# Another interleaving of two graphs' steps on each engine

## The chip, the cores and the metric
One core of a Trainium2 chip. The metric is the device time of one execution in microseconds; lower is better. The core's engines are TensorE (PE, with its weight loads as PEld), VectorE (DVE), ScalarE (ACT), GpSimd (POOL) and SyncE (SP, which here issues the DMAs). Each runs its own instructions in order and waits for others by semaphores.

## What is computed
Sixteen graphs of 512 nodes with 256 features each, and a 512 x 512 adjacency. Every graph goes through four blocks, each of the form x = x + block(relu(layernorm(x)), adj):

```
block 0  two layers of graph attention: 4 heads of 128 (elu behind), then 1 head of 256
block 1  three layers: attention from two score columns, residual, layernorm,
         gelu(h @ W1 + b1) @ W2 + b2 with W1 256x1024, W2 1024x256, residual, layernorm
block 2  one attention like those, without weights
block 3  scores ha @ h.T masked by adj, softmax, @ h, elu
attention: e[i,j] = leaky_relu(a[i] + b[j]), masked by adj, softmax over the sources, @ values
```
The graphs are independent of one another.

## The kernel before
One core holds two graphs at a time, `UNITS = 2`: graph 0 and graph 1, each with its own buffers and four PSUM banks of its own (`ring`). There are 16 / 2 = 8 turns. The work on one graph is a list of 92 steps that `steps_of` writes down once for all engines, for example `("max", 3)` or `("up", (1, 2))`. Each engine's program goes over steps and for each issues what is its own; for many steps an engine has nothing to do.

One attention n (0 to 3 the heads, 4 the second layer, 5 to 7 in block 1, 8 in block 2) takes these steps:

- max: PE writes two columns as rows into two banks (L694, `arow`, `brow`); DVE adds the mask to the first and takes the maximum (L1001, four times), then three or four small operations (L1006 to L1009) give the shift. ACT makes the leaky scores from the second (L601, four operations), POOL adds the mask to them (L506, four).
- weights: PE writes the shift as a row (L694, from `cols`), DVE subtracts it (L1017, four), ACT takes exp (L611, four).
- gather: PE multiplies the weights with the values (L786, L707), DVE scales the results (L1048, L1038).
- elu: ACT exp (L615), DVE (L1060), for the heads.

The others: mask (DVE L934 to L941, PE L720, ACT), moments (DVE L951 to L953, then POOL L480 to L483, a power in three operations), norm and scaled (ACT L560, L569; POOL L513 and L514 for scaled), turn (PE transposes L701, ACT copies L546), proj1, proj2 (PE, ACT), score (DVE L968 or L980), up and down (the two products of the feed-forward part, L707, four steps each a layer; ACT L546 reads up, DVE L1068 reads down), resid (DVE), dotproj, dotscore, dotturn, dotout (block 3; DVE L1109 to L1115 and ACT L631 are dotscore's, PE L701 from Z dotturn's).

In what order an engine takes the two graphs' steps is written out by hand in `ORDER`, a string of 184 digits for each engine: each digit says of which graph the next step is. `BEHIND` says how many of graph 1's last steps stand over to the next turn. `turn_of` makes one turn's list from both:

```
    at = [0, n - BEHIND[engine]]
    for u in map(int, ORDER[engine]):
        name, k = STEPS[at[u] % n]
        turn.append((name, u, k, -1 if u and at[u] < n else 0))
        at[u] += 1
```
Each engine runs its turn once before a hardware loop without the steps that stand over (`first_of`), seven times in the loop (`Fori(1, TURNS)`), and then those that stand over (`last_of`). Waits are on counts that follow from the step and the turn, so they hold in any order that doesn't block itself. SP has no such string: in its loop it waits for `summed` of a graph, loads that graph's next features and adjacency, waits for `out` and stores.

Of the kernel before, what the change touches and what calls it, by code (L numbers as in the profile page):

```python
# [20 lines left out]
ACT = mybir.ActivationFunctionType  # L21
# [18 lines left out]
def steps_of():  # L40
# [11 lines left out]
    for l in range(LAYERS):  # L52
# [6 lines left out]
        if l < LAYERS - 1:  # L59
# [7 lines left out]

STEPS = steps_of()

BEHIND = {"PE": 2, "DVE": 1, "ACT": 1, "POOL": 24}  # L70
ORDER = {
    "PE": ("10001000110010100110011010101110101001010100110011000101010110000101001010101100010110101001"
           "01101001111010110011000110001010100101101110101011000110101000011010100101101010111101011111"),
    "DVE": ("00101001001010010100110111001100101010011010011100100010100100011111001100010000100001101110"
            "11101001110101100000001011101100111001110111010011001010001001010000110101111011011110011111"),
    "ACT": ("00001001010011000110110010101100110111001100100011011000001001010100011010111100001011010110"
            "10010111010101001101000110001011010011110110100011101000110001110101010001100111101101110111"),
    "POOL": ("11111011111111111110100011110011110100011011001010001101011000010011011010001011110011010011"
             "10101011110100001001000110101101000101110000101011110010010010101000110101010000010000000000"),
}  # L80


def turn_of(engine):

    n = len(STEPS)
    at = [0, n - BEHIND[engine]]
    turn = []
# [4 lines that stand above are left out]
    assert at == [n, 2 * n - BEHIND[engine]], (at, n)  # L92
    return turn
# [1081 lines left out]
```

## Time and profile before

| | us |
|---|---|
| median of 3 runs | 3689.94 (3688.07 to 3693.58) |
| the profiled execution | 3685.24 |
| its span, first to last instruction | 3683.5 |
| PE busy | 3227.3 (88%) |
| DVE busy | 2240.7 (61%) |
| ACT busy | 1776.3 (48%) |
| POOL busy | 1333.8 (36%) |
| mean granted TensorE clock | 0.953 |

Busy time is the time in which an engine executes; an engine that waits for a semaphore is idle, and the profile names what it inferred as the releaser. Where it names none it says "issue". The ends of matmuls are modelled, so that two of them overlap by 0.16 us in the rows when PE goes on without a pause.

### The profile page before, as it was taken

Reading aid. Unit: us, or ns where it says so; the run is one execution under the profiler, and the core shown is the slowest. Engines: PE = TensorE matmul, PEld = TensorE weight load, DVE = VectorE, ACT = ScalarE, POOL = GpSimd, SP = SyncE. Lnnn points to the kernel's source line nnn. Section 1 sums busy time; section 2 is a strip of 40 time slices with the busy share of each in tenths; the row PEclk is TensorE's granted clock in tenths of the full one; section 3 lists DMA queues with packets and bytes.
Section 4 is the critical chain, followed back from the end, with each engine's and each line's share of the span. In section 5 each row is a group of like instructions: output and inputs, shape, how many; then the busy total and the mean of one; then the engine's idle time right before and its main releaser. Section 6 shows DMA issues by size and latency. Waiting matters only on the chain.

```text
span 3683.5 us, 50834 instructions
## 1 busy us (share of the span) xinstructions
PE 3227.3 (88%) x14552; PEld 2410.8 (65%) x14552; DVE 2240.7 (61%) x7509; ACT 1776.3 (48%) x3015; POOL 1333.8 (36%) x1280
## 2 busy tenths in 40 slices
PE   6899888998889987899888998889988899888997
PEld 4667666676666666666666666666666666666665
DVE  6754676546765467654676555855558555586555
ACT  4554455443554435544365443654436444364543
POOL 4343242442424424344243441424414244143431
PEclk8999989999899999999989999999999999999999
DMA  5000000001000010000100000000000000000000
GB/s 170 1 1 1 18 29 1 1 1 40 9 1 1 1 41 7 1 1 9 33 7 1 1 18 24 7 1 1 18 25 7 1 1 18 25 7 1 1 1 12
DMA packets 34967, 49.84 MB, mean 14 GB/s; under 512 B 2128, under 2 KB 24400, under 8 KB 34640
## 3 DMA queue, kind: packets, MB, share of 16 engines
q1 hardware_dynamic: 34640, 46.03, 3.9%
q8 instruction: 138, 2.26, 0.3%
q14 instruction: 189, 1.55, 0.1%
HBM read 37.64 MB, written 8.39 MB: 12 GB/s over the span
## 4 chain that ended last, share of the span: by engine, by line
issue 35%; PE 29%; DVE 16%; POOL 15%; ACT 3%; DVEq 1%; POOLq 0%; DMA 0%; SPq 0%; ACTq 0%
PE ring L707 19%; POOL Z L506 5%; PE ring L786 5%; DVE junk L1001 4%; POOL HX L513 3%; DVE Z L1017 2%; POOL norm_c L482 2%; DVE junk L968 2%; POOL HX L514 2%; PE ring L822 2%; PE ring L701 1%; PE ring L694 1%; ACT Z L611 1%; DVE cols L1009 1%; DVE G L1060 1%
## 5 line engine op out<-in xcount | busy, mean ns | idle before, releaser
L707 PE MATMUL ring<-HT,FW 128*128 128x512 f32 x1536 | 680.0, 594 | 20.3 <-ACT HT L546 18.8
L480 POOL TENSOR_TENSOR norm_c<-mv,c_eps 128x4 f32<-128x4 f32 x160 | 39.7, 248 | 1370.4 <-DVE norm_c L953 1368.9
L506 POOL TENSOR_TENSOR Z<-Z,MN 128x512 f32<-128x512 f32 x320 | 364.7, 1170 | 440.7 <-ACT Z L601 440.5
L707 PEld LDWEIGHTS ring<-HT,FW 128*128 128x128 f32 x1536 | 285.5, 190 | 341.4 <-issue 333.5
L611 ACT ACTIVATE Z<-Z,ab 128x512 f32<-128x512 f32 x576 | 370.6, 711 | 269.8 <-DVE Z L1017 269.7
L1017 DVE TENSOR_TENSOR Z<-Z,ring 128x512 f32<-128x512 f32 x576 | 358.1, 681 | 93.1 <-PE ring L694 80.4
L601 ACT ACTIVATE Z<-ring,ab 128x512 f32<-128x512 f32 x576 | 346.9, 689 | 104.6 <-PE ring L694 104.6
L506 POOL TENSOR_TENSOR Z<-Z,MT 128x512 f32<-128x512 f32 x256 | 287.6, 1155 | 289.2 <-ACT Z L601 289.2
L707 PE MATMUL ring<-FW,V 128*128 128x256 f32 x1536 | 370.0, 384 | 1.3 <-issue 1.3
L707 PE MATMUL ring<-FW,G 128*128 128x256 f32 x1536 | 363.0, 379 | 0.0
L1048 DVE RECIPROCAL rden<-ring 128x1 f32<-128x1 f32 x576 | 88.1, 162 | 408.8 <-PE ring L786 249.4
L786 PE MATMUL ring<-HX,Z 128*128 128x257 f32 x1280 | 316.6, 403 | 15.2 <-ACT Z L611 15.2
L707 PEld LDWEIGHTS ring<-FW,G 128*128 128x128 f32 x1536 | 292.3, 190 | 40.0
L707 PEld LDWEIGHTS ring<-FW,V 128*128 128x128 f32 x1536 | 290.8, 193 | 41.3 <-issue 3.0
L786 PEld LDWEIGHTS ring<-HX,Z 128*128 128x128 f32 x1280 | 258.5, 204 | 74.4 <-ACT Z L611 22.6
L569 ACT ACTIVATE Z<-Z,norm_c 128x256 f32<-128x256 f32 x192 | 99.5, 588 | 409.7 <-POOL norm_c L483 409.7
L707 PE MATMUL ring<-HX,Z 128*128 128x257 f32 x1280 | 291.5, 380 | 0.0
L694 PE MATMUL ring<-ident,cols 128*128 128x128 f32 x576 | 101.7, 304 | 208.4 <-DVE cols L1009 203.3
L1068 DVE TENSOR_TENSOR Z<-ring,HX 128x256 f32<-128x256 f32 x192 | 81.0, 422 | 332.2 <-PE ring L707 331.7
L707 PEld LDWEIGHTS ring<-HX,Z 128*128 128x128 f32 x1280 | 242.9, 190 | 35.5
L1001 DVE CUSTOM_DVE_ANT_0 junk<-ring,MT 128x512 bf16<-128x512 f32 x320 | 201.7, 686 | 72.4 <-issue 53.2
L694 PEld LDWEIGHTS ring<-ident,cols 128*128 128x128 f32 x576 | 67.5, 148 | 253.9 <-issue 181.1
(144 smaller groups left out, 5665.9 us busy)
## 6 DMA issues: line engine op xcount, KB each, us to landing
Z<-in_adj SPq DMA_DIRECT2D x16, 1024.0 KB, 7.0
V<-in_x SPq DMA_DIRECT2D x16, 512.0 KB, 4.0
out<-Z SPq DMA_DIRECT2D x16, 512.0 KB, 3.1
FW<-in_L_gnn_W SPq DMA_DIRECT2D x6, 1024.0 KB, 10.8
W<-in_L_gnn_W SPq DMA_DIRECT2D x2, 512.0 KB, 8.3
s_row<-in_L_gnn_attn_w SPq DMA_DIRECT2D x6, 128.0 KB, 10.2
fb2row<-in_L_gnn_b SPq DMA_DIRECT2D x1, 384.0 KB, 5.5
g1row<-in_L_gnn_g SPq DMA_DIRECT2D x1, 384.0 KB, 6.0
```

The source lines that it names most:

```text
L506: pool.tensor_tensor(z[:, t, :], z[:, t, :], masks(u, n)[0][:, t, :], ALU.add).then_inc(S["masked"][u], 1)
L513: link(pool.tensor_tensor(HX[u][:, :, 0:D], z, over_nodes(gain[:, l, :]), ALU.mult))
L569: ins = act.activation(dst, src, ACT.Identity, bias=norm_c[u][:, 3, t:t + 1], scale=norm_c[u][:, 1, t:t + 1])
L601: act.activation(weights(u, n)[:, t, :], bank(u, key)[:, :], ACT.Relu, bias=a_cols(u, n)[:, t:t + 1]).then_inc(S["leaky"][u] if t < T - 1 ...
L611: act.activation(z, z, ACT.Exp, bias=a_flat(u, n)[:, t:t + 1]).then_inc(S["exp"][u], 1)
L694: ins = pe.transpose(b[:, t * P:(t + 1) * P], col[:, t:t + 1].broadcast_to([P, P]), ident[:, :])
L707: ins = pe.matmul(b[:, 0:width], lhs(k), rhs(k), start=(k == 0), stop=(k == chunks - 1))
L786: ins = pe.matmul(into[t][:, 0:width], z[:, s, t * P:(t + 1) * P], values(u, n, s), start=(s == 0), stop=(s == T - 1))
L1001: ins = dve.tensor_tensor_reduce(junk[u][:, t, :], bank(u, key)[:, :], masks(u, n)[1][:, t, :], 1.0, -3e38, ALU.add, ALU.max, c[:, 0, t:t ...
L1017: dve.tensor_tensor(z[:, t, :], z[:, t, :], bank(u, key)[:, :], ALU.subtract).then_inc(S["shifted"][u] if t < T - 1 else freed(u, key), 1)
L1048: at[t] = take(dve.reciprocal(rden[u][:, t:t + 1], bank(u, key)[:, width:width + 1]))
L1068: dve.tensor_tensor(R2(u, t), bank(u, key)[:, 0:D], HX[u][:, t, 0:D], ALU.add).then_inc(freed(u, key), 1)
```

## The change
Only the four strings and the four counts change. Steps, instructions, waits, buffers and SP's program stay.

```
-BEHIND = {"PE": 2, "DVE": 1, "ACT": 1, "POOL": 24}
+BEHIND = {"PE": 5, "DVE": 4, "ACT": 3, "POOL": 0}
 ORDER = {
-    "PE": ("10001000110010100110011010101110101001010100110011000101010110000101001010101100010110101001"
-           "01101001111010110011000110001010100101101110101011000110101000011010100101101010111101011111"),
-    "DVE": ("00101001001010010100110111001100101010011010011100100010100100011111001100010000100001101110"
-            "11101001110101100000001011101100111001110111010011001010001001010000110101111011011110011111"),
-    "ACT": ("00001001010011000110110010101100110111001100100011011000001001010100011010111100001011010110"
-            "10010111010101001101000110001011010011110110100011101000110001110101010001100111101101110111"),
-    "POOL": ("11111011111111111110100011110011110100011011001010001101011000010011011010001011110011010011"
-             "10101011110100001001000110101101000101110000101011110010010010101000110101010000010000000000"),
+    "PE": ("11110010001000110010011011011001001001001100111101010100101010011000110010101001110001101010"
+           "11010111010010010101011001001001101010010110110100101010110111000010010101100011010111101011"),
+    "DVE": ("11010001101010000101100101100001010101110100110111001100010100011010010110110110001010001100"
+            "01110101010111001100010001010010011111110111011010100000111000000100110011101011011011101011"),
+    "ACT": ("11000010100101010010101010010000111100111101010110010011001010010010101011001001101011010101"
+            "01101001100101001101000101010110100010110101011001100110101001011001111010000110110111011101"),
+    "POOL": ("00010000111100010010000001111100000111001011110010010101011110001110000110110010011001001111"
+             "01111110010010100001001100001010100111101001111000001101000000101011110110100111001111111111"),
 }
```
Written out, with the graph in brackets and only the steps in which the engine has work. PE in the first attention layer, before and after:

```
before  turn0 proj1 max0(0) mask(1) weights0 max1 gather0(0) turn0(1) weights1 max2(0) proj1 max0(1)
        gather1(0) weights0 max1(1) weights2(0) gather0(1) max3(0) weights1 max2 gather1(1) gather2(0)
        weights2(1) weights3(0) max3(1) gather3(0) gather2(1) turn1(0) weights3(1) proj2 max4(0)
        gather3(1) weights4 gather4(0)
after   turn0 proj1(0) mask(1) max0 weights0 max1 gather0 weights1(0) turn0(1) max2(0) proj1 max0(1)
        gather1(0) weights0 max1(1) weights2(0) gather0 weights1(1) max3(0) max2(1) gather2 weights3
        gather3(0) gather1(1) turn1(0) weights2 max3(1) proj2 max4(0) gather2 weights3(1) weights4(0)
        gather3(1) gather4(0)
```
PE in the second feed-forward layer of block 1:

```
before  down0 down1 down2(1) turn2(0) down3(1) up0 up1(0) max6(1) up2(0) weights6(1) up3(0) gather6(1)
        down0 down1(0) turn2(1) down2 down3(0) up0 up1(1) max7(0) up2(1) weights7(0) up3(1) gather7(0)
after   down2 down3(1) turn2 up0(0) max6(1) up1 up2(0) weights6(1) up3(0) gather6(1)
        down0 down1(0) turn2(1) down2 down3(0) up0 up1(1) max7(0) up2 up3(1) weights7(0) down0(1) gather7(0)
```
POOL, where it differs most:

```
before  max0(0) moments norm(1) max1 max2(0) ones max0 max1(1) max3(0) max2 max3(1)
        ... moments5 moments(0) scaled4(1) max8(0) ... next turn: xbeta moments5 moments max8(1)
after   max0(0) moments norm ones(1) max1(0) max0(1) max2 max3(0) max1 max2 max3(1)
        ... scaled4 xbeta(1) moments5 moments max8 moments(0) moments5 moments max8(1)
```
On ACT, max8(1) comes behind dotscore(0) instead of ahead of it, max4(0) behind weights3(1). On DVE, mask(0) comes between dotscore(1) and dotturn(1) of the turn before.

## Rows read from the trace of the kernel before
**Rows 1.** The page's line of busy times, with share and instructions.

```profile
PE 3227.3 (88%) x14552; PEld 2410.8 (65%) x14552; DVE 2240.7 (61%) x7509; ACT 1776.3 (48%) x3015; POOL 1333.8 (36%) x1280
```
**Rows 2.** Windows over four turns of the loop, 1090.99 to 2913.85, summed.

```profile
sum 1822.86, PE 1607.51 PEld 1201.47 DVE 1114.21 ACT 886.13 POOL 665.20; mean PE 401.88 PEld 300.37 DVE 278.55 ACT 221.53 POOL 166.30
```
**Rows 3.** The list of waits: total us, times, longest us.

```profile
PE ring L694 <- DVE cols L1009: 203.3, 92, 8.4
...
DVE Z L1017 <- POOL Z L506: 12.7, 29, 1.2
```
**Rows 4.** Timeline of PE from max6(1) to gather6(1): start, us, what, idle before.

```profile
1631.06 1.04 PE L694 MATMUL ring<-ident,ab 128*128 128x128 f32 x8
1631.93 3.60 PE L707 MATMUL ring<-HT,FW 128*128 128x512 f32 x8
1637.36 0.65 PE L694 MATMUL ring<-ident,cols 128*128 128x128 f32 x4 [1.83 <-DVE cols L1009]
...
1641.28 3.64 PE L786 MATMUL ring<-HX,Z 128*128 128x257 f32 x16
```
**Rows 5.** Timeline of PE: up after turn1(1), weights6(0), weights7(0).

```profile
1585.61 7.13 PE L707 MATMUL ring<-HT,FW 128*128 128x512 f32 x16 [1.18 <-ACT HT L546]
...
1598.63 0.65 PE L694 MATMUL ring<-ident,cols 128*128 128x128 f32 x4 [1.13 <-DVE cols L1009]
...
1675.74 0.65 PE L694 MATMUL ring<-ident,cols 128*128 128x128 f32 x4 [1.48 <-DVE cols L1009]
```
**Rows 6.** Timelines around max8(0): POOL's scaled4(1), DVE's score3(0), PE's max8(0).

```profile
1748.56 2.36 POOL L513 TENSOR_TENSOR HX<-Z,g1row 128x1024 f32<-128x1024 f32 x1
...
1751.13 2.39 DVE L968 CUSTOM_DVE_ANT_0 junk<-HX,s_row 128x256 bf16<-128x256 f32 x1
1753.45 0.08 DVE L968 DVE_READ_ACCUMULATOR2_ANT ab<- 128x1 f32 x1
1753.45 0.42 DVE L968 CUSTOM_DVE_ANT_0 junk<-HX,s_row 128x256 bf16<-128x256 f32 x1
...
1756.07 1.35 PE L694 MATMUL ring<-ident,ab 128*128 128x128 f32 x8 [2.49 <-DVE ab L973]
```
**Rows 7.** Timelines of DVE, POOL and PE at the two dotscores, weights8(1) and dotout(0).

```profile
1384.55 0.16 DVE L1115 SCALAR_TENSOR_TENSOR dmax<-dmax 128x4 f32<-128x4 f32 x1
...
1797.42 4.48 POOL L506 TENSOR_TENSOR Z<-Z,MT 128x512 f32<-128x512 f32 x4 [7.93 <-ACT Z L601]
...
1798.87 0.84 DVE L1113 TENSOR_SCALAR dmax<-dmax 128x4 f32<-128x4 f32 x1
...
1800.85 1.07 DVE L1115 SCALAR_TENSOR_TENSOR dmax<-dmax 128x4 f32<-128x4 f32 x1
...
1804.97 1.11 PE L694 MATMUL ring<-ident,cols 128*128 128x128 f32 x4 [8.35 <-DVE cols L1009]
...
1815.59 7.09 PE L707 MATMUL ring<-HX,G 128*128 128x256 f32 x32
```
**Rows 8.** Timelines of PE and DVE at the border of two turns.

```profile
1387.82 3.44 PE L701 MATMUL ring<-ident,Z 128*128 128x128 f32 x16 [4.44 <-ACT Z L631]
...
1391.20 1.23 DVE L934 TENSOR_SCALAR MN<-Z 128x2048 bf16<-128x2048 int32 x1 [3.31 <-issue]
...
1393.77 1.06 PE L720 MATMUL ring<-identb,MN 128*128 128x128 bf16 x16 [2.51 <-DVE MN L941]
```
**Rows 9.** Window over the first attention layer of one turn: busy us, instructions.

```profile
1414.58:1503.90 89.32, 71.74 (x474) 61.79 (x473) 75.83 (x217) 59.95 (x105) 44.97 (x41) 0.93 0.00 1
```
**Rows 10.** Timelines of that layer: DVE's first max, ACT, POOL, DVE's weights4(0).

```profile
1414.58 0.69 DVE L1001 CUSTOM_DVE_ANT_0 junk<-ring,MT 128x512 bf16<-128x512 f32 x1 [1.44 <-issue]
...
1421.26 2.56 ACT L611 ACTIVATE Z<-Z,ab 128x512 f32<-128x512 f32 x4 [2.00 <-DVE Z L1017]
1423.73 2.40 ACT L601 ACTIVATE Z<-ring,ab 128x512 f32<-128x512 f32 x4
...
1433.80 4.50 POOL L506 TENSOR_TENSOR Z<-Z,MN 128x512 f32<-128x512 f32 x4 [4.80 <-ACT Z L601]
...
1498.62 2.48 DVE L1017 TENSOR_TENSOR Z<-Z,ring 128x512 f32<-128x512 f32 x4 [0.84 <-PE ring L694]
```

## The prediction
> **What bounds the kernel now.** I read the busy line of the page first: PE is busy 88% of the span, DVE 61%, ACT 48%, POOL 36% [rows 1]. No engine is full, so the order of waits on PE sets the time. The windows over four whole turns of the loop, cut at PE's first up step, give 1822.86 us, so 455.7 a turn, with PE busy 401.9 and DVE only 278.6 [rows 2]. So a turn holds some 54 us in which PE does nothing, and an order can win no more than that. The list of waits names the owner of most: PE at the row transposes (L694) waits for the DVE chain that ends at L1009, 203 us in 92 waits [rows 3]. In what follows a step is called by its name, number and graph, as max6(1) for graph 1.
>
> The timeline of PE then gives the places. In the feed-forward layers every max step is followed by one 3.44 us step of the other graph, then weights, which needs the DVE result of max. DVE takes about 6 us for it, so PE idles 1.83, 1.13, 1.48 and 1.48 us [rows 4, 5] (the last, at 1714.12, has a row like the one before). Before max8(0) it idles 2.49 [rows 6], before weights8(1) 8.35 [rows 7], and at the border between two turns 4.44 and 2.51 [rows 8]. The rest is the first attention layer: 89.3 us in which PE is busy 71.7 and DVE 75.8 [rows 9].
>
> **What is not changed.** Each engine issues the same instructions; only their order moves, so busy times stay. SP's program is untouched (it waits for summed and out as before); the adjacency of the next turn lands long before it is used. From the two strings I wrote out, for each engine, the steps in which it has work, and compared them. On PE a step count that stands over moves only the place of the loop's border: the seven PE steps around it come in the same sequence before and after. I go through the turn, with the durations of the rows.
>
> **Feed-forward layers.** After the change max6(1), max7(0) and max7(1) have two 3.44 us steps behind them instead of one. From PE's start of max to its start of weights takes 1637.36 - 1631.06 = 6.3 us in the first case [rows 4] and less in the others, and 0.87 + 2 x 3.44 = 7.75 covers it: the idle times 1.83, 1.48 and 1.48 go. In the last two the step after weights is now down of the same graph as the ups, which needs ACT's reading of the last up: ACT has its pass of max between and ends about 0.5 us late, so 0.98 each stays won. At max6(0) the ups before it are now three, POOL's scaled1(0) is done by then and doesn't slow the DVE chain: the 1.13 goes. A turn step followed at once by its own up costs 1.18 for ACT's copy [rows 5]; turn1(1) gets a down step between, turn2(0) loses its own: nothing in sum. max5(1) keeps one step. Sum 1.83 + 2 x 0.98 + 1.1 = 4.9, say 5.0 us a turn. What is late next is the gather's wait for exp: POOL's mask pass takes 4.5 us and starts 0.8 after ACT's; that ends before the gather in each of the four by 1 us or more. turn2(0) and turn3(0) now come after two down steps (6.9 us) where the chain needs 6.5: hidden, but thinly.
>
> **max8(0).** Its wait is DVE's score3(0), in which one of eight 0.42 us products took 2.39, while POOL ran scaled4(1) [rows 6]. POOL's new order puts scaled4(1) and the xbeta sum right behind their inputs, ahead of graph 0's moments, and nothing else of POOL lies there. So 2.0 of the 2.49 us go. The Trainium skill, page "SBUF — State Buffer", section "Who interferes with whom", says why: a DVE instruction with two SBUF inputs and a GpSimd instruction that reads SBUF shut each other out for their whole length. By that rule the new place of scaled4(1), beside DVE operations of the gather with PSUM inputs, costs nothing.
>
> **weights8(1).** DVE's dotscore(0) ends in three small operations of 0.84 to 1.07 us (first and last shown); for graph 1 such a one takes 0.16 [rows 7]. The slow ones lie inside POOL's mask pass of max8(1) (1797.4 to 1801.9). ACT now takes dotscore(0) before max8(1), so that pass comes only after them: 2.5 us go, and 0.7 more because POOL's late xbeta sum of graph 1 no longer slows the DVE moments before. Then the pass itself stands later: ACT 1801.3 to 1803.7, POOL 1802.1 to 1806.6, exp done 1808.1, while the gather8(1) behind dotturn(0) starts at 1805.3 and takes its four parts 0.87 apart: it ends about 1812.5 where it ended 1815.8. So 3.2 us a turn.
>
> **The border of the turns.** DVE idles 3.31 us marked issue before mask0(0) [rows 8]: that is its loop's end. In the new order mask0(0) comes before dotturn(1), in DVE's wait for ACT, and the border lies between dotout(0) and dotproj(1), where DVE waits for PE anyway. PE's mask0(0) then follows dotturn(1) at once: 2.5 us go. Against it PE's own border moves from a wait of 4.44 us, which hid it, to the place between dotout(0) and turn4(1), where PE has no wait. No row shows PE's border bare. Bounds: nothing (it was hidden before), and DVE's 3.31. I take 1.0, nearer to nothing, because dotout's 32 matmuls (7.1 us) have no wait inside them behind which the border could not be read ahead. The skill, "Advanced Engine Details and Errata", section "Engine Queue Depths", gives TensorE a queue of 64 instructions; by that the border is read ahead wholly, and the sum would be 7 us less.
>
> **First attention layer.** Here the orders differ most: graph 0 is pushed ahead, graph 1 follows later. I walked it with: ACT pass of max 2.4, of weights 2.6 [rows 10], DVE 3.0 for max (4.7 beside a POOL pass), 2.5 for weights, 1.4 for gather, POOL pass 4.5 [rows 10]. Times count from the end of PE's dotscore(1), 1387.82 - 4.44 = 1383.4 in the rows [rows 8]. DVE starts max0(0) at 29.0 (before: 1414.58 - 1383.4 = 31.2 [rows 10]). POOL then has ones(1) queued ahead of its pass of max1(0), and that waits for ACT's norm0(1): pass at 42.8 to 47.3, and weights1(0) on DVE ends at 48.0. POOL takes max0(1) before max2(0): weights2(0) ends at 65.5. max3(0) comes before max1(1): gather3(0) is read at 87.7, with elu0, gather1, weights2 and max3 of graph 1 still to do, which fill DVE to about 99. Then ACT has weights3(1) ahead of max4(0), which makes POOL's pass of max4(0) late by 4.5: weights4(0) ends near 114.7; before, 1498.62 + 2.48 = 117.7 [rows 10]. So 3.0 us a turn, the 2.5 of the border's mask included: the reorder itself yields 0.5. Its bounds: DVE's idle in the window, 89.3 - 75.8 = 13.5, on the good side, and on the bad side the four queue swaps unhidden, 3.9 + 3 x 4.5 = 17.4. I take the walk.
>
> **The sum.** 5.0 + 2.0 + 3.2 = 10.2 in each of 8 turns, 81.6; 3.0 - 1.0 = 2.0 at each of 7 seams, 14. Together 95.6 off the profiled execution's 3685.2: 3589.6. The median of the three runs stands 4.7 above that execution: 3594.
>
> **Rivals.**
> First, the other side: the first layer turns bad. POOL and ACT are in order, and at four places a pass of graph 0 now waits behind one of graph 1. Where DVE has nothing else to do, each costs its 4.5 (one 3.9), 17.4 a turn: -81.6 + 7 x (17.4 - 2.5 + 1.0) = +30, 3720. It decides from 13.2 us lost a turn. For it: the walk itself meets all four, and hides them only with work of graph 1 that happens to be ready; against it: DVE waited for POOL at L1017 only 12.7 us in the whole span [rows 3], and it is busy 85% of this window. Chance 0.09. A weaker form, 6 us a turn lost instead of 0.5 won, gives 3594 + 46 = 3640: 0.16.
> Second, cover is not what limits the feed-forward steps: exp, later by the shifted ACT and POOL passes, holds the gathers by what weights no longer waits. Then the 5.0 are lost: 3634. For it: ACT's up steps stand ahead of its max pass. Against: 1 us of slack in each. Chance 0.12.
> Third, PE's border is bare, 3.3 us or more: 3594 + 16 = 3610, in the likeliest's own range (3575 to 3615).
> Fourth, the first layer wins more: with half of DVE's idle there, 6.7 instead of 0.5, 3594 - 43 = 3551. Chance 0.13.
> The likeliest 0.46, and 0.04 that all cancels.
>
> Some 0.2% (7 us) is what a measurement of this kernel can tell from no change. Range 3550 to 3655. Faster 0.87, same 0.04, slower 0.09.
>
> **What would show it.** The turn should measure 443 to 446 us. Right, if PE has no idle before weights6(1), weights7(0), weights7(1), the score3(0) products all take 0.42, and the three dmax operations of graph 0 fall to 0.17 us. The border: an idle of PE before turn4(1). The first layer: the time on DVE from max0(0) to the end of weights4(0), 86.5 before [rows 10], 85.7 by the walk. Wrong, if POOL passes of graph 0 are what ends DVE's idle at L1017 there for over 13 us a turn.

## The result and the profile after

| | before | after |
|---|---|---|
| median, us | 3689.01 (3685.42 to 3693.58, 4 runs) | 3576.37 (3572.01 to 3580.39, 4 runs) |
| the profiled execution | 3685.24 | 3572.01 |
| its span | 3683.5 | 3570.3 |
| PE busy | 3227.3 | 3191.4 |
| span less PE busy | 456.2 | 378.9 |
| mean granted TensorE clock | 0.953 | 0.963 |

The changed kernel takes 0.9694 of the time before (95% interval 0.9677 to 0.9711): 112.6 us less. The forecast was 95.6 less, at 3594 us.

The span fell by 113.2 us. PE's idle time (span less busy) fell by 77.3, and PE's busy time by 35.9 with the same 14552 matmuls. The forecast had only the first kind of gain, since it held that "busy times stay". The page's line, which answers to [rows 1]:

```profile
PE 3191.4 (89%) x14552; PEld 2391.6 (67%) x14552; DVE 2151.6 (60%) x7509; ACT 1786.7 (50%) x3015; POOL 1339.0 (38%) x1280
```

DVE fell by 89 us at the same count: by the start and end times in the traces 2331 of its operations lie beside one of POOL's, where it was 2816. The windows over four turns answer to [rows 2]: us, then busy time and instructions of PE, PEld, DVE, ACT and POOL, granted clock, DMA share, GB/s. First after, then before:

```profile
1060.81:2822.07 1761.26, 1586.29 (x7265) 1187.58 (x7265) 1068.35 (x3713) 891.22 (x1505) 667.35 (x632) 0.97 0.03 11
```

```profile
1090.99:2913.85 1822.86, 1607.51 (x7265) 1201.47 (x7265) 1114.21 (x3713) 886.13 (x1505) 665.20 (x633) 0.95 0.03 10
```

A turn is 440.3 us where it was 455.7. PE is busy 396.6 of it (401.9 before), so 43.7 are idle (53.8): 10.1 of the 15.4 us won per turn are waits, 5.3 are matmuls that ran faster. The list of waits answers to [rows 3] (total us, times, longest us):

```profile
DVE Z L1017 <- POOL Z L506: 142.0, 186, 3.4
PE ring L694 <- DVE cols L1009: 139.5, 56, 5.3
```

The wait of PE for the DVE chain fell from 203.3 to 139.5 us, and from 92 occurrences to 56. DVE itself now waits longer for POOL's mask passes, 142 us instead of 12.7.

**The feed-forward layers.** These rows are PE's timeline in the same stretches as [rows 4 to 6]: weights6(1), then weights7(0) with the down and the gather behind it, weights7(1) with its down, max8(0), weights8(0).

```profile
1584.52 7.03 PE L707 MATMUL ring<-HT,FW 128*128 128x512 f32 x16
1591.38 0.60 PE L694 MATMUL ring<-ident,cols 128*128 128x128 f32 x4
...
1631.51 0.60 PE L694 MATMUL ring<-ident,cols 128*128 128x128 f32 x4
1632.72 1.99 PE L707 MATMUL ring<-FW,V 128*128 128x256 f32 x8 [0.61 <-ACT G L546]
...
1636.27 3.64 PE L786 MATMUL ring<-HX,Z 128*128 128x257 f32 x16
...
1669.07 0.60 PE L694 MATMUL ring<-ident,cols 128*128 128x128 f32 x4
1670.32 1.99 PE L707 MATMUL ring<-FW,V 128*128 128x256 f32 x8 [0.65 <-ACT G L546]
...
1707.12 1.08 PE L694 MATMUL ring<-ident,ab 128*128 128x128 f32 x8 [1.16 <-DVE ab L973]
...
1712.54 0.65 PE L694 MATMUL ring<-ident,cols 128*128 128x128 f32 x4 [0.88 <-DVE cols L1009]
```

Behind two up steps (7.03 us) the weights row has no idle before it. The down steps behind weights7(0) and weights7(1) wait 0.61 and 0.65 for ACT's reading of the last up, against 0.5 forecast. weights6(0) has no idle either, but a down step stands behind it too and waits 0.61, which the forecast had left out. The gathers behind them have no idle (1636.27 is one), so the second rival, in which exp holds the gathers, did not come true.

**weights8(1) and the border.** PE's timeline, answering to [rows 7, 8]: max8(1) and weights8(1), then dotout(0), the new place of PE's border and graph 1's dotproj, then dotturn(1), mask(0), dotout(1) and turn0(0).

```profile
1746.04 1.04 PE L694 MATMUL ring<-ident,ab 128*128 128x128 f32 x8
1752.35 1.01 PE L694 MATMUL ring<-ident,cols 128*128 128x128 f32 x4 [5.27 <-DVE cols L1009]
...
1763.31 7.08 PE L707 MATMUL ring<-HX,G 128*128 128x256 f32 x32
1770.23 1.07 PE L701 MATMUL ring<-ident,HX 128*128 128x128 f32 x8
1772.13 3.69 PE L707 MATMUL ring<-HT,C 128*128 128x512 f32 x8 [0.82 <-ACT HT L546]
...
1790.59 3.34 PE L701 MATMUL ring<-ident,Z 128*128 128x128 f32 x16 [4.44 <-ACT Z L631]
1793.76 1.06 PE L720 MATMUL ring<-identb,MN 128*128 128x128 bf16 x16
1794.65 7.15 PE L707 MATMUL ring<-HX,G 128*128 128x256 f32 x32
1801.64 1.04 PE L701 MATMUL ring<-ident,HX 128*128 128x128 f32 x8
```

The idle before weights8(1) is 5.27 where it was 8.35, and the 2.51 before mask(0) is gone. Between dotout(0) and turn4(1), at 1770.23, where PE's border now stands, there is no idle. Over the eight turns of this trace it is never above 0.04 us.

And dotout(1), the same 32 matmuls, takes 7.15 us where [rows 8] had 8.82. The row of 8.82 is the longest of its kind: over the eight turns before it took 7.1 to 8.8, 8.0 in the mean, and after it 7.1 to 7.2. Windows over it show the clock, in the same columns as above; first before, then after:

```profile
1394.67:1403.50 8.83, 8.83 (x37) 7.42 (x35) 2.27 (x10) 3.77 (x6) 3.96 (x5) 0.81 0.01 4
```

```profile
1794.65:1801.80 7.15, 7.15 (x37) 6.23 (x35) 1.45 (x3) 3.68 (x6) 2.40 (x2) 1.00 0.01 2
```

Before, the granted clock was 0.81 in the mean there: part of the step ran at the lower of the two levels (1.2 GHz), behind idle times of 4.44 and 2.51 us. After, PE had only the 4.44, with 3.34 us of dotturn at partly the lower clock behind it (granted clock 0.57), and dotout ran at 2.4 GHz throughout.

**DVE at the same places.** The last product of score3(0), the end of dotscore(0), and the mask of the next turn between dotscore(1) and dotturn(1):

```profile
1706.22 0.42 DVE L968 CUSTOM_DVE_ANT_0 junk<-HX,s_row 128x256 bf16<-128x256 f32 x1
...
1748.64 0.17 DVE L1113 TENSOR_SCALAR dmax<-dmax 128x4 f32<-128x4 f32 x1
1748.85 0.16 DVE L1114 TENSOR_TENSOR dmax<-dmax 128x4 f32<-128x4 f32 x1
1749.04 0.16 DVE L1115 SCALAR_TENSOR_TENSOR dmax<-dmax 128x4 f32<-128x4 f32 x1
...
1787.44 1.23 DVE L934 TENSOR_SCALAR MN<-Z 128x2048 bf16<-128x2048 int32 x1
...
1790.48 0.18 DVE L1119 RECIPROCAL rden<-dden 128x4 f32<-128x4 f32 x1 [0.61 <-ACT Z L631]
```

All eight products take 0.42 (one took 2.39), and the dmax operations 0.16 and 0.17 (0.84 to 1.07 before).

**The first attention layer.** The window from max0(0) on DVE to the end of weights4(0), answering to [rows 9]:

```profile
1813.80:1900.60 86.80, 69.38 (x466) 59.17 (x465) 72.67 (x216) 58.68 (x104) 45.87 (x41) 0.96 0.00 1
```

It is 86.8 us (the same stretch before was 86.5, the walk said 85.7), so the stretch itself didn't shrink. The walk's points, counted in another turn from the end of PE's dotscore(1) at 1344.7, as forecast and as the trace has them: start of max0(0) 29.0 and 27.9; end of weights1(0) 48.0 and 46.2; of weights2(0) 65.5 and 64.3; read of gather3(0) 87.7 and 88.4; end of weights4(0) 114.7 and 114.6.

### The profile page after: what moved, and what is told of

Its sections match the earlier page's. It is cut to its first block, busy times and chain, and to the rows that moved or that the text cites. A ratio compares the mean times of both kernels' runs of the same rounds, so it can differ in the third digit from the quotient of the medians.

```text
span 3570.3 us, 50814 instructions
## 1 busy us (share of the span) xinstructions
PE 3191.4 (89%) x14552; PEld 2391.6 (67%) x14552; DVE 2151.6 (60%) x7509; ACT 1786.7 (50%) x3015; POOL 1339.0 (38%) x1280
## 4 chain that ended last, share of the span: by engine, by line
PE 43%; issue 25%; DVE 15%; POOL 10%; ACT 5%; DVEq 0%; POOLq 0%; DMA 0%; ACTq 0%; SPq 0%
PE ring L707 30%; PE ring L786 7%; DVE junk L1001 4%; POOL Z L506 3%; POOL HX L513 3%; PE ring L701 2%; PE ring L694 2%; POOL HX L514 2%; DVE Z L1017 2%; DVE junk L968 2%; ACT Z L601 2%; PE ring L822 2%; POOL norm_c L482 1%; ACT Z L611 1%; DVE cols L1009 1%
## 5 line engine op out<-in xcount | busy, mean ns | idle before, releaser
L506 POOL TENSOR_TENSOR Z<-Z,MN 128x512 f32<-128x512 f32 x320 | 372.0, 1195 | 412.5 <-ACT Z L601 412.5
L1017 DVE TENSOR_TENSOR Z<-Z,ring 128x512 f32<-128x512 f32 x576 | 369.4, 684 | 215.4 <-POOL Z L506 142.0
L611 ACT ACTIVATE Z<-Z,ab 128x512 f32<-128x512 f32 x576 | 379.8, 713 | 222.7 <-DVE Z L1017 221.2
L694 PE MATMUL ring<-ident,cols 128*128 128x128 f32 x576 | 99.5, 303 | 146.8 <-DVE cols L1009 139.5
L1001 DVE CUSTOM_DVE_ANT_0 junk<-ring,MN 128x512 bf16<-128x512 f32 x256 | 161.3, 686 | 109.9 <-issue 109.9
## 6 DMA issues: line engine op xcount, KB each, us to landing
FW<-in_L_gnn_W SPq DMA_DIRECT2D x6, 1024.0 KB, 10.7
```

The lines of the kernel that those rows point to most:

```text
L506: pool.tensor_tensor(z[:, t, :], z[:, t, :], masks(u, n)[0][:, t, :], ALU.add).then_inc(S["masked"][u], 1)
L611: act.activation(z, z, ACT.Exp, bias=a_flat(u, n)[:, t:t + 1]).then_inc(S["exp"][u], 1)
L694: ins = pe.transpose(b[:, t * P:(t + 1) * P], col[:, t:t + 1].broadcast_to([P, P]), ident[:, :])
L1001: ins = dve.tensor_tensor_reduce(junk[u][:, t, :], bank(u, key)[:, :], masks(u, n)[1][:, t, :], 1.0, -3e38, ALU.add, ALU.max, c[:, 0, t:t ...
L1017: dve.tensor_tensor(z[:, t, :], z[:, t, :], bank(u, key)[:, :], ALU.subtract).then_inc(S["shifted"][u] if t < T - 1 else freed(u, key), 1)
```

## The experiments

The edits of the strings are told as lists of steps; in all else each kernel is the one named. "Idle" is the profiled span less PE busy.

| run | us, median (runs) | ratio to before, 95% | idle | PE busy |
|---|---|---|---|---|
| x1_seam | 3676.54 (10) | 0.9971 [0.9942, 0.9999] | 441.0 | 3205.5 |
| x6_border | 3673.57 (7) | 0.9975 [0.9954, 0.9997] | 443.2 | 3204.7 |
| x2_ffn | 3643.42 (4) | 0.9878 [0.9859, 0.9897] | 430.9 | 3213.6 |
| x3_first | 3676.20 (9) | 0.9971 [0.9961, 0.9981] | 456.7 | 3216.6 |
| x4_pool | 3666.18 (4) | 0.9943 [0.9927, 0.9960] | 439.3 | 3223.7 |
| x5_act | 3673.22 (5) | 0.9962 [0.9948, 0.9976] | 445.1 | 3223.1 |
| y1_border | 3571.48 (4) | 0.9685 [0.9669, 0.9702] | 380.1 | 3201.7 |
| y3_busy | 3581.54 (4) | 0.9720 [0.9704, 0.9737] | 352.2 | 3224.5 |
| a2_again | 3578.85 (4) | 0.9711 [0.9689, 0.9734] | 376.4 | 3199.9 |
| y2_first | 3591.76 (4) | 0.9749 [0.9728, 0.9770] | 382.7 | 3205.5 |
| z2_act4 | 3571.63 (4) | 0.9684 [0.9668, 0.9700] | 380.0 | 3190.7 |
| z1_both | 3577.95 (4) | 0.9705 [0.9689, 0.9721] | 378.7 | 3191.1 |

The kernel before had medians of 3685.77 to 3686.97 beside these runs; its trace has 456.2 and 3227.3 in the last two columns. The last two columns are of one execution each. For x1_seam and x6_border that was the fastest of the run (3648.2 and 3649.6).

**One part of the change at a time, made in the kernel before.**

x1_seam, on DVE alone:
```
-before  dotscore(1) dotturn(1) | mask(0) moments(0) ...     (| is the loop's border)
+x1      dotout(0) | dotproj(1) ... dotscore(1) mask(0) dotturn(1) moments(0) ...
```


> The kernel before, with only DVE's steps around the seam of two turns in the new order: mask0(0) ahead of dotturn(1), and DVE's loop border between dotout(0) and dotproj(1). Theory of waits (the prediction's): PE's mask0(0) starts 2.5 us earlier in 7 seams, so about -17 us, PE busy stays 3227. Rival, clock: the shorter pause also keeps PE at its upper clock level in dotturn(1), dotout(1) and proj1(0); PE busy falls by 10 us or more and the time by 25 to 35 us.

x6_border, on DVE alone, the border without the reorder:
```
-before  dotscore(1) dotturn(1) | mask(0)
+x6      dotout(0) | dotproj(1) ... dotscore(1) dotturn(1) mask(0)
```


> The kernel before, with nothing but DVE's loop border moved to between dotout(0) and dotproj(1); the order of steps stays. DVE then takes mask0(0) right after dotturn(1), without the 3.31 us before it, so PE's mask0(0) would start about 3.1 us earlier than before but 1 us later than dotturn(1) allows. If the place of the border is what counts, it gains nearly as much as the reordered seam (14 to 17 us); if the order of mask0(0) and dotturn(1) is, under 5.

Both gain about 10 to 13 us, and in both traces PE's idle before mask(0) is nothing at every border. So the place of the border is enough to take that wait away. Whether mask ahead of dotturn adds anything, these runs are too scattered to tell. Their executions scatter far more than others of this kernel: x1_seam from 3648.2 to 3696.4. The granted clock goes with it, 0.960 in the fastest and 0.948 in the slowest, and 0.955 to 0.957 at 3651.5 to 3670.6. The waits of x1_seam's profiled execution were 15.2 us shorter than before, near the forecast 7 x 2.5 = 17.5; its matmuls were 21.8 shorter, and its span 37 shorter. That is what the rival had forecast, but the median keeps only 10 of it, and its interval all but reaches 1 (0.9999).

x2_ffn, on PE, ACT and POOL (DVE's order is the same there before and after), from the end of the second attention layer to the end of the last feed-forward layer:
```
-PE  ... up0 up1(0) max6(1) up2(0) weights6(1) up3(0) ...    and so on
+PE  ... up0(0) max6(1) up1 up2(0) weights6(1) up3(0) ...
```


> The kernel before, with the new order on all four engines only from the end of the second attention layer to the end of the last feed-forward layer. Theory of waits: idle before weights6(1), weights7(0), weights7(1) and weights6(0) goes, 0.5 us each comes back before two down steps: -5.0 us in 8 turns, -40 us. Rival: the gathers wait for exp instead, under -10.

43 us. The stretch from turn1(0), here and below the step ahead of the first up, to turn4(0) fell from 235.3 to 230.6 us a turn, 4.7 where 5.0 were forecast. That is 38 in 8 turns; PE's idle fell by 25 in all and its busy time by 14.

x3_first, all engines, block 0's two attention layers in the new order:
```
-PE  ... gather0(0) turn0(1) weights1 max2(0) ...
+PE  ... gather0 weights1(0) turn0(1) max2(0) ...
```


> The kernel before, with the new order on all four engines only in the two attention layers of block 0. Theory of waits: the reorder yields 0.5 us a turn, -4 us in all (-10 to +5). Rival, POOL's and ACT's queues: each of four swapped passes costs its 4.5 us, up to +17 a turn, +100 us. Rival, clock: the first turn and the half-speed stretches decide, PE busy changes by over 10 us.

10.3 us. Idle is the same as before (456.7 against 456.2) and PE busy is 10.7 less: alone, the new order takes no idle away in the sum. All of the gain is matmuls that ran faster.

x4_pool, POOL alone:
```
-POOL  moments5 moments(0) scaled4(1) max8(0) ...
+POOL  scaled4 xbeta(1) moments5 moments(0) max8(0) ...
```


> The kernel before, with only POOL's scaled4(1) and xbeta(1) put ahead of graph 0's moments 5. Theory of waits: the 2.39 us product of score3(0) falls to 0.42, PE's idle before max8(0) from 2.49 to about 0.5, xbeta no longer slows graph 1's moments: 2.0 to 2.7 us a turn, -16 to -22 us. If the turn's length is also set by where the half-speed stretches of TensorE fall, the turn shortens by a step that is not the idle removed, and PE's busy sum falls by more than 5 us.

19.6 us, of which 16.9 are idle. This is max8(0) with its forecast remainder, and 1.1 us a turn less before weights8(1) (7.24 where it was 8.35). PE's timeline of both:

```profile
1743.54 1.08 PE L694 MATMUL ring<-ident,ab 128*128 128x128 f32 x8 [0.51 <-DVE ab L973]
...
1790.74 1.11 PE L694 MATMUL ring<-ident,cols 128*128 128x128 f32 x4 [7.24 <-DVE cols L1009]
```

x5_act, ACT alone:
```
-ACT  max8(1) dotscore(0)
+ACT  dotscore(0) max8(1)
```


> The kernel before, with only ACT's dotscore(0) put ahead of its max8(1). Theory of waits: the three dmax operations of graph 0 fall to 0.17 us, PE's idle before weights8(1) from 8.35 to 5.9, the gather behind it gives 0.5 back: -2.5 us a turn, -20 us. Rival: POOL's mask pass, now later, holds gather8(1) by the same 2.5 us: no change.

12.6 us where 20 were expected. Before weights8(1) PE now waits 5.9 to 6.2, at least 2.1 less than before; 5.27 is reached only in the whole change, which has x4's edit too:

```profile
1793.95 1.11 PE L694 MATMUL ring<-ident,cols 128*128 128x128 f32 x4 [6.21 <-DVE cols L1009]
```

The five parts' gains make 96 us with x1, 99 with x6; the whole is 112.6. Four small pieces of the change were in none of these runs: on DVE down0(1) of the last layer ahead of gather8(0) and dotturn(0) ahead of graph 1's last moments, and the new places of ACT's and POOL's loop borders (on POOL 24 steps of graph 1 stood over, now none do).

**Parts of the changed kernel put back, or something added to it.**

y1_border, the changed kernel with PE's loop border back in its wait before dotturn(1):
```
-BEHIND = {"PE": 5, ...}
+BEHIND = {"PE": 2, ...}      # same sequence of steps on PE
```


> The changed kernel with PE's loop border put back to between dotscore(1) and dotturn(1), where PE waits 4.4 us for ACT; the order of steps is the changed one. If the border at its new place costs what the prediction took (1.0 us a turn), this is 7 us faster than the changed kernel; with the skill's queue of 64 instructions, and as the changed kernel's own trace shows no idle there, it is the same within 5 us.

3571.5, where the changed kernel had 3576.4, with ranges that overlap (3570.4 to 3583.5 and 3572.0 to 3580.4). This run alone could hardly tell the forecast's 7 us from nothing. The traces can: idle before turn4(1), with PE's border there, is at most 0.04 us in the changed kernel's and 0.24 in that of a2_again, the same kernel (0.28 in z2_act4, with the same order on PE).

y3_busy, the changed kernel with eight matmuls that nobody reads, ahead of dotturn(1), where PE waits 4.44 us:
```
+def keep_busy(key, times):
+    b = begin(key)
+    for _ in range(times):
+        pe.matmul(b[:, 0:D], ident[:, :], W3T[:, 0, :], start=True, stop=True)
 ...
+    if u == 1: keep_busy(("probT", 0), 8)
```


> The changed kernel, with eight matmuls that nothing reads (128x128 by 128x256) in PE's 4.4 us wait before dotturn(1) in every turn: more work for PE, none of it on the path, 3.5 us long. Theory of waits: no change, or slower by what sticks out, 0 to +5 us. Theory of the clock: PE stays at its upper level, dotturn(1) takes 2 us instead of 3.1 and what follows is not at half speed: 1 us or more a turn, -7 to -20 us.

```profile
1790.14 3.62 PE L707 MATMUL ring<-W3T,ident 128*128 128x256 f32 x16
1794.66 1.97 PE L701 MATMUL ring<-ident,Z 128*128 128x128 f32 x16 [0.90 <-ACT Z L631]
1796.46 1.06 PE L725 MATMUL ring<-identb,MN 128*128 128x128 bf16 x16
```

dotturn takes 1.97 us instead of 3.34, so the clock had held. But the whole took 3581.5 us, 2.7 more than the changed kernel run again (3578.85, a2_again below), inside both ranges. Windows over one turn, from dotturn(1) to turn0(0) and from there to turn1(0), show where the gain went; first a2_again, then y3_busy:

```profile
1793.29:1804.31 11.02, 11.02 (x65) 10.09 (x66) 3.47 (x14) 6.05 (x10) 3.97 (x5) 0.87 0.01 3
1804.31:1941.85 137.54, 113.32 (x677) 94.39 (x676) 106.74 (x339) 83.58 (x150) 57.63 (x55) 0.94 0.01 5
```

```profile
1794.66:1804.50 9.84, 9.84 (x64) 8.79 (x65) 3.56 (x14) 5.83 (x10) 3.99 (x5) 1.00 0.01 3
1804.50:1946.89 142.39, 117.30 (x678) 98.17 (x677) 106.75 (x339) 83.49 (x150) 57.68 (x55) 0.90 0.01 5
```

The clock is 1.00 over the border and lower in block 0's attention behind it. Over the whole span the border stretches are 12.5 us shorter than in a2_again and the attention stretches 15.1 longer, of which 11.9 are PE busy. The lower level was put off, not avoided.

a2_again and y2_first: the changed kernel again, and the same with block 0's attention layers in their order of before.
```
-PE  ... gather0 weights1(0) turn0(1) max2(0) ...
+PE  ... gather0(0) turn0(1) weights1 max2(0) ...
```


> The changed kernel once more, each engine with the same instructions in the same order: the yardstick for the three runs beside it. Expected 3576 us, within 6, as the medians of the changed kernel so far differ by no more than that between sets of runs.

> The changed kernel with the order of block 0's attention layers put back as it was before, on all four engines; all else as changed. That part alone, made in the kernel before, brought 10 us. If the parts add up, this kernel takes 3576 + 10 = 3586 us. If the part is worth more within the whole (the parts' gains alone add up to 96 us, the whole gave 113), it takes up to 3603. If the 17 us over the sum come from TensorE's clock alone, whatever the order of this layer, it takes 3576 to 3586 and the share of the profile at the lower granted clock stays as in the changed kernel.

12.9 us between the two, 3591.8 against 3578.9: 6.3 of idle and 5.6 of PE busy. Inside the whole, the new order of this layer does take some idle away; the changed kernel's own traces differ by 3.7 in idle (376.4 to 380.1). The part is worth 13 in the whole against 10 alone, a difference of no more than the scatter of the medians. The whole exceeds the sum by 14 to 17 us, and what holds them stays open: the four pieces in no run, or parts that are worth more together.

z2_act4 and z1_both, on the changed kernel, two of the places where my walk had a pass of graph 0 queued:
```
z2:  -ACT  weights3(1) max4(0)      +ACT  max4(0) weights3(1)
z1:  z2, and  -POOL  ones(1) max1(0)      +POOL  max1(0) ones(1)
```


> The changed kernel, and on ACT the step max4(0) put ahead of weights3(1). In the trace of the changed kernel the chain of graph 0 ends in this place with ACT's pass of max4(0) at 1453.3, behind weights3(1), then POOL's pass 1454.0 to 1458.5, while DVE had waited 2.6 us for it. Theory (waits decide): the pass starts some 2.1 us earlier, weights4(0) on DVE with it, and 8 turns give 17 us: 3559 against 3576. Rival (what POOL and DVE have beside each other then is as long as the wait was, or graph 1 loses in weights3(1) what graph 0 gains): no more than 4 us either way.

> The kernel before in this set of runs (max4(0) ahead of weights3(1) on ACT), and besides on POOL the pass of max1(0) ahead of ones(1). In the trace of the changed kernel POOL idles 2.8 us ahead of ones(1) and starts the pass of max1(0) at 1385.6, right behind it. Theory (waits decide): the pass starts up to 1.6 us earlier and a further 12 us go: about 3547. Rival: ones(1) ends up to 4.5 us later then and graph 1's chain with it, which takes the DVE slots of graph 0's next steps: up to 10 us slower than the run with ACT's step alone.

z2 is 7.2 us faster than the changed kernel in the same set of runs (3571.6 against 3578.9, ranges 3570.0 to 3572.5 and 3575.4 to 3588.7): less than the 17 of the theory and more than the 4 of the rival. Against the changed kernel's first set of runs (3576.4) it is 4.7. DVE's wait for POOL's pass went, as the timelines show. DVE's wait in a2_again:

```profile
1892.09 2.47 DVE L1017 TENSOR_TENSOR Z<-Z,ring 128x512 f32<-128x512 f32 x4
1897.20 0.69 DVE L1017 TENSOR_TENSOR Z<-Z,ring 128x512 f32<-128x512 f32 x1 [2.64 <-POOL Z L506]
```

DVE in z2, weights3(1) and weights4(0) without a pause; then its reading of gather4(0):

```profile
1891.65 4.87 DVE L1017 TENSOR_TENSOR Z<-Z,ring 128x512 f32<-128x512 f32 x8
...
1900.56 0.17 DVE L1048 RECIPROCAL rden<-ring 128x1 f32<-128x1 f32 x1 [0.60 <-PE ring L786]
```

PE in z2, gather3(1) and then gather4(0):

```profile
1893.15 2.55 PE L786 MATMUL ring<-V,Z 128*128 128x129 f32 x16 [1.20 <-ACT Z L611]
1895.53 1.95 PE L707 MATMUL ring<-V,Z 128*128 128x129 f32 x16
1897.32 3.64 PE L786 MATMUL ring<-HX,Z 128*128 128x257 f32 x16
```

weights4(0) ended 4.7 us earlier (1896.5 against 1901.2), of which 1.7 were won before max4(0); but gather4(0) on PE stands behind gather3(1) and began 1.6 earlier (1897.3 against 1898.9). The wait that was removed had others beside it: PE's idle in the whole is no lower in z2_act4 (380.0 against 376.4 in a2_again), and what is won is PE busy (3190.7 against 3199.9). Here the first half of gather4(0) took 3.64 us where it had 4.26. A turn went from 441.4 to 440.4.

In z1, weights1(0) on DVE ended 2.1 us closer to max0(0), and DVE then idled longer before max0(1), 5.32 instead of 2.81, which began 0.4 later than in z2. Its turn is z2's, and its median 6 above it: nothing gained. The lowest medians, of z2_act4 and y1_border, stand 5 us below the changed kernel's first set of runs, and their ranges overlap with it; z2's lies below a2_again's. So a gain of z2_act4 is likely, and its size is not settled.

## Why the prediction was right, and by how much off

The forecast took seven waits off PE's timeline and walked one layer through. The table cuts PE's timeline at the first matmul of the steps named and sums the stretches over the whole span, in us. A minus in "busy less" is busy time that rose. The last column is the time at the lower clock level before and after, worked out from the granted clock.

| stretch | forecast, idle | time, before and after | idle less | busy less | at the lower level |
|---|---|---|---|---|---|
| turn1(0) to turn4(0): feed-forward, max8(0) | 56.0 | 1881.9, 1832.9 | 38.6 | 10.3 | 13.7, 0 |
| max8(1) to turn4(1): weights8(1) | 25.6 | 216.9, 197.0 | 23.0 | -3.0 | 64.9, 47.8 |
| dotturn(1) to turn0(0): the border's mask | 17.5 | 103.1, 78.4 | 13.6 | 11.1 | 48.2, 22.2 |
| turn0(0) to turn1(0): block 0's attention | 3.5 | 1145.7, 1125.5 | 1.9 | 18.3 | 208.6, 186.8 |

With the 7.0 that PE's own border was to cost, the forecasts make 95.6. Step by step, per turn:

- **Feed-forward, 5.0, and max8(0), 2.0.** The mechanisms were right: no idle before weights6(1), 7(0), 7(1); 0.6 left at the downs (0.5 forecast); the score products at 0.42. Alone they gave 4.7 (x2_ffn) and, at max8(0), 2.0 (0.51 left, x4_pool). Together 6.1 of 7.0: in the whole change max8(0) has 1.16 left. Its cause is that score3(0) on DVE starts right behind ACT's norm of graph 0 (both at 1703.8 in the trace), so that chain, not the slow product, is the end now. The rule that the forecast cited from the Trainium skill, page "SBUF — State Buffer", section "Who interferes with whom", agrees with this trace: the product takes 0.42 us with no POOL operation beside it, and it took 2.39 beside one.
- **weights8(1), 3.2.** 8.35 to 5.27, so 3.1; between the steps' starts 2.7 (27.46 to 24.77 us, max8(1) to turn4(1), mean of six turns). Of the 3.1, x4_pool shows 1.1 for POOL's order where the forecast had 0.7.
- **The border.** DVE's 2.5 was right for the border that was read. But the forecast took it seven times, and the wait stood at six borders of the trace before, 2.0 to 2.5 us long, so 13.6 and not 17.5. PE's 1.0 was wrong, the lower bound right: no idle at 1770.23. The Trainium skill, "Advanced Engine Details and Errata", section "Engine Queue Depths", gives TensorE a queue of 64 instructions, and the trace agrees: nothing was idle there. The sum was 7 us too small for that.
- **First attention layer, 3.0 with the border's mask.** The walk met every point within 2 us and the end within 0.1. The mark of its rival was over 13 us a turn in which DVE waits at L1017 for POOL in this layer. The list of waits of the window above gives 6.5, with 2.6 the longest:

```profile
DVE Z L1017 <- POOL Z L506: 6.5, 8, 2.6
```

The other 11 of the 142 / 8 = 17.8 us a turn lie behind this layer. Taken out of the changed kernel, the reorder itself is worth 13 us (y2_first), 1.6 a turn, where I had 0.5. The walk was right on the waits of this layer and blind to the rest: the table has 1.9 us less idle here in all and 18.3 less busy, half of all that PE's busy time lost.
- **The missing term.** "Busy times stay" failed: PE busy fell by 35.9 us. The time at the lower clock level fell from 350 to 265 us over the span, in the same stretches in which matmuls ran faster: at 1.2 of 2.4 GHz half of the time is lost, so these 85 us are worth some 42 to an engine that never waits, as an estimate. In one place the cause is shown. dotout(1) ran at the lower level behind an idle time that went (8.83 to 7.15 us, clock 0.81 to 1.00). In x1_seam and x6_border, which take away little more than this idle time, it takes 7.1 to 7.2 at every border; in x2_ffn, x3_first, x4_pool and x5_act, which leave it, it takes 8.1 to 8.9 at most of them. In block 0's attention idle hardly changed, and why PE spent less time at the lower level there stays open. I had forecast 95.6 of idle and got 77.3, and 35.9 came on top. The idle terms were 18 too large and this one was not there; what is left of the two is the 17 us between forecast and result. That the two errors run against each other is luck; the mechanism of the waits was right, and the size of the gain was right in part by chance.

The idle gain fell short in the feed-forward part and max8(0): 2.3 us a turn, so 18 in 8 turns. PE's idle time there is 11.9 before and 7.2 after, 4.7 less where 7.0 were forecast. Short are max8(0) (0.7), the down step behind weights6(0) (0.61, left out of the forecast), weights5(1) (0.90 where it was 0.42) and weights8(0), which waits 0.88 in every full turn. Before, it had no wait in every other turn, when the matmuls ahead of it ran slowly. That last one is idle time only in name: the stretch as a whole fell by 6.1, as faster matmuls gave back 1.3.

The likeliest case held, and its inner range, 3575 to 3615, by 1 us. The turn, 440.3 us, came out below the 443 to 446 forecast.

## What to carry to other kernels

Walk the queue of every engine, with durations from the trace: here it gave each of seven waits to within 1 us, and missed three small new ones of 0.5 to 0.9. Then ask for the same idle times whether the matmuls behind them run at the lower clock in the profile's windows; if so, a wait taken away can be worth more than its length. Here it was half as much again in all (113 us for 77 of idle), but it ranged from 1.1 times (x5_act, 12.6 for 11.1) to 1.7 times (x2_ffn, 43 for 25), and x3_first won 10 with no idle less. After each wait removed, look for the next one on the path before counting it in full: z2_act4 took 2.6 us a turn off DVE, and the turn fell by 1.

## What the runs showed of the hardware that I had not expected

- Turn lengths repeat to 0.1 us in some traces. The spacing of turn1(0) in the trace is 450.6 us from the second or third turn on in x1_seam, x6_border and x2_ffn, three different kernels whose idle times differ by 12 us. In the changed kernel it alternates, 442.5 and 438.1; in z1_both and z2_act4 it is 440.3 in every turn but the first. It isn't so in all: a2_again, the changed kernel once more, has 438.2 to 442.5 in no steady order. The clock's change of level and the turn's idle times seem to settle on each other; that is a reading, no run shows the mechanism.
- One kernel's executions can spread by 48 us (x1_seam) with the granted clock between 0.948 and 0.960, while another's stay within 6 (x2_ffn, 0.956 and 0.957). A single profile of the first kind says little: its span was 37 below that of before and its median 10.
- Work that keeps PE busy through a wait holds the clock behind it (dotturn 1.97 us against 3.34), and the total did not move (y3_busy): the lower level comes in the next layer instead (granted clock 0.90 there against 0.94 in the turn shown).
